# Factorization machine over 50,000 features: x and V interleaved in DRAM, one 34 KB run per partition, three large slots

### What is the reference?

```python
xf = x.astype(V.dtype)
xv = xf @ V
sum_sq = jnp.sum(xv * xv, axis=-1)
sq_sum = xf @ jnp.sum(V * V, axis=-1)
y = g_bias + xf @ bias + (0.5 * (sum_sq - sq_sum))[:, None]
```

### Which lines change?

The host now writes, for each of 48 chunks of eight tiles and each partition, eight rows of x (32 KB) and behind them eight rows of V (2080 bytes) in one run, which is padded to a pitch of 35,072 bytes. The V in a run belongs to the next chunk; the V of the first chunk is loaded alone, and the last run carries the V of the tail. Three slots of 34,848 bytes per partition take the place of eight slots of x and two of V. Conversion, check and products go on in parts of two tiles, out of a ring of six bf16 buffers. A slot is loaded again when VectorE has checked its last part, which is also after it has split the V of the slot. The last chunk comes as V and four parts with a semaphore each; the tail's pieces are contiguous for each partition, and land in slot 0.

```diff
-        x_int = [sb(f"x_int{s}", [P, CHUNK * BATCH], I32) for s in range(BODY_CHUNKS)]
-        x_bf = [sb(f"x_bf{s}", [P, CHUNK * BATCH], BF16) for s in range(BODY_CHUNKS)]
-        v_raw = [sb(f"v_raw{s}", [P, GROUP * VB], F32) for s in range(BODY_GROUPS)]
-        w_bf = [sb(f"w_bf{s}", [P, GROUP, WCOLS], BF16) for s in range(BODY_GROUPS)]
+        row_in = [sb(f"row_in{s}", [P, ROW_WORDS], I32) for s in range(SLOTS)]      # SLOTS = 3
+        x_bf = [sb(f"x_bf{s}", [P, CHUNK * BATCH], BF16) for s in range(RING)]      # RING = 6
+        v_first = sb("v_first", [P, V_WORDS], F32)
+        w_bf = [sb(f"w_bf{s}", [P, GROUP, WCOLS], BF16) for s in range(SLOTS)]
...
         @block.sync
-            def load_body(body, first):
-                for k in range(BODY_CHUNKS):
-                    if k % PER_GROUP == 0:
-                        s = k // PER_GROUP
-                        if not first:
-                            sp.wait_ge(w_ready, (body - 1) * BODY_GROUPS + s + 1)
-                        load_v(v_landed, body, s)
-                    if not first:
-                        sp.wait_ge(x_converted, (body - 1) * BODY_CHUNKS + k + 1)
-                    load_x(x_landed, body, k)
+            def load_row(landed, c, s):
+                sp.dma_start(row_in[s][:, :], x_main[c, :, 0:ROW_WORDS]).then_inc(landed[s], 16)
...
+            sp.dma_start(v_first[:, :], v_start[:, :]).then_inc(v_first_landed, 16)
+            for s in range(SLOTS):
+                load_row(row_landed, s, s)
...
+            def reload_row(body, s):
+                sp.wait_ge(x_checked, (body - 1) * BODY_SUBS + (s + 1) * SUBS)
+                load_row(row_landed, body * SLOTS + s, s)
...
+            s = SLOTS - 1
+            sp.wait_ge(x_checked, (CHUNKS - SLOTS) * SUBS)
+            sp.dma_start(row_in[s][:, X_WORDS:ROW_WORDS], x_main[CHUNKS - 1, :, X_WORDS:ROW_WORDS]).then_inc(last_v_landed, 16)
+            for k in range(SUBS):
+                words = slice(k * CHUNK * BATCH, (k + 1) * CHUNK * BATCH)
+                sp.dma_start(row_in[s][:, words], x_main[CHUNKS - 1, :, words]).then_inc(last_sub_landed[k], 16)
+            sp.wait_ge(x_converted, (CHUNKS - SLOTS + 1) * SUBS)
+            for i in range(len(PIECES)):
+                load_piece(piece_landed, i)
...
         @block.scalar
+            def convert(body, s, k, first, last=False):
+                at = s * SUBS + k
+                done = body * BODY_SUBS + at
+                if last and s == SLOTS - 1:
+                    act.wait_ge(last_sub_landed[k], 16)
+                elif k == 0:
+                    act.wait_ge(row_landed[s], (body + 1) * 16)
+                if not first or at >= RING:
+                    act.wait_ge(step_summed, done - RING + 1)
+                    act.wait_ge(x_checked, done - RING + 1)
+                nc.scalar.copy(x_bf[at % RING][:, :], x_sub(s, k)).then_inc(x_converted, 1)
...
         @block.vector
             def body_steps(body, first=False, last=False):
+                for s in range(SLOTS):
+                    c = body * SLOTS + s
+                    nxt = (s + 1) % SLOTS
+                    for k in range(SUBS):
+                        at = s * SUBS + k
+                        check(body * BODY_SUBS + at, at=at)
+                        if k == 0 and not (last and s == SLOTS - 1):
+                            if not first or s >= 2:
+                                dve.wait_ge(step_summed, (c - 1) * SUBS)
+                            split(v_part(s, GROUP), w_bf[nxt], GROUP, prep_step, (c + 1) * PREP_STEPS, w_ready)
+                        elif k == 0:
+                            dve.wait_ge(last_v_landed, 16)
+                            split(v_part(s, TAIL), w_bf_tail, TAIL, tail_prep_step, 0, w_tail_ready)
```

More of the change, by code:

```diff
@@ L24 @@
 CHUNK = 2
-PER_GROUP = GROUP // CHUNK
-BODY_GROUPS = 2
-BODY_CHUNKS = BODY_GROUPS * PER_GROUP
+SUBS = GROUP // CHUNK
+SLOTS = 3
+RING = 6
+BODY_SUBS = SLOTS * SUBS
 TILES = -(-VOCAB // P)
[L29 to L33, removed]
-LAST_ROWS = VOCAB - (TILES - 1) * P
+CHUNKS = TILES // GROUP
+BODIES = CHUNKS // SLOTS
+ALL_SUBS = CHUNKS * SUBS
+TAIL = TILES - CHUNKS * GROUP
+TAIL_ROW = CHUNKS * GROUP * P
+LAST_ROWS = VOCAB - (TILES - 1) * P
+assert CHUNKS % SLOTS == 0 and BODY_SUBS % RING == 0
+X_WORDS = GROUP * BATCH
+V_WORDS = GROUP * VB
+ROW_WORDS = X_WORDS + V_WORDS
+PITCH = -(-ROW_WORDS // 64) * 64
 FULL = TAIL - 1
 PAIRS = [(t, min(2, FULL - t), P) for t in range(0, FULL, 2)]
[L40 to L44, removed]
+PIECES = [(h, *piece) for h in range(HALVES) for piece in (*PAIRS, (FULL, 1, LAST_ROWS))]
+PIECE_AT = [h * TAIL * BANK + t * BANK for h, t, _, _ in PIECES]
+ALL_STEPS = ALL_SUBS + len(PIECES)
+HALF_STEPS = [ALL_STEPS - len(PIECES) // HALVES, ALL_STEPS]
+HALF_0_AFTER = HALF_STEPS[0]
 assert HALVES == 2 and 1 < TAIL <= GROUP and CHUNK * BATCH >= 2 * BANK
+assert ALL_SUBS % RING == 0 and HALVES * TAIL * BANK <= X_WORDS
 WCOLS = 2 * P
@@ L54, with fm_kernel @@
 BF16_256 = 0x4380
[L57 to L67, removed]
+def fm_kernel(nc, x_main, x_tail, x_last, v_start, g_bias, out):
     with ExitStack() as ctx:
@@ L104, in fm_kernel @@
         count_ps = ctx.enter_context(nc.psum_tensor("count_ps", [P, BANK], F32))
-        x_landed = [sem(f"x_landed{s}") for s in range(BODY_CHUNKS)]
-        v_landed = [sem(f"v_landed{s}") for s in range(BODY_GROUPS)]
-        v_tail_landed = sem("v_tail_landed")
+        row_landed = [sem(f"row_landed{s}") for s in range(SLOTS)]
+        last_v_landed = sem("last_v_landed")
+        last_sub_landed = [sem(f"last_sub_landed{k}") for k in range(SUBS)]
+        piece_landed = [sem(f"piece_landed{i}") for i in range(len(PIECES))]
+        v_first_landed = sem("v_first_landed")
         g_landed = sem("g_landed")
@@ L116, in fm_kernel @@
         w_tail_ready = sem("w_tail_ready")
-        chunk_summed = sem("chunk_summed")
+        step_summed = sem("step_summed")
         top_folded = sem("top_folded")
@@ L129, in fm_kernel @@
         flag_ready = sem("flag_ready")
-        wide_x_landed = [sem(f"wide_x_landed{s}") for s in range(BODY_CHUNKS)]
-        wide_v_landed = [sem(f"wide_v_landed{s}") for s in range(BODY_GROUPS)]
+        wide_row_landed = [sem(f"wide_row_landed{s}") for s in range(SLOTS)]
+        wide_piece_landed = [sem(f"wide_piece_landed{i}") for i in range(len(PIECES))]
         wide_x_converted = sem("wide_x_converted")
@@ L146, in half, with x_sub, v_part, piece_in @@
             return t[:, h * BANK:(h + 1) * BANK]
+        def x_sub(s, k):
+            return row_in[s][:, k * CHUNK * BATCH:(k + 1) * CHUNK * BATCH]
+        def v_part(s, n):
+            return row_in[s][:, X_WORDS:X_WORDS + n * VB].bitcast(F32)
+        def piece_in(i):
+            _, _, n, rows = PIECES[i]
+            return row_in[0][0:rows, PIECE_AT[i]:PIECE_AT[i] + n * BANK]
         block = ctx.enter_context(nc.Block())
@@ L170, in load_tail @@
[L170 to L177, removed]
@@ L179, in _ @@
-            load_body(0, True)
-            sp.dma_start(v_raw_tail[:, :], v_tail[:, :]).then_inc(v_tail_landed, 16)
-            sp.dma_start(g_sb[:, :], g_bias[:, :]).then_inc(g_landed, 16)
[L182 to L186, removed]
+            def load_row(landed, c, s):
+                sp.dma_start(row_in[s][:, :], x_main[c, :, 0:ROW_WORDS]).then_inc(landed[s], 16)
@@ new lines, in load_piece @@
+            def load_piece(landed, i):
+                h, t, n, rows = PIECES[i]
+                src = x_tail[h, :, t * BANK:(t + n) * BANK] if rows == P else x_last[h, :, :]
+                sp.dma_start(piece_in(i), src).then_inc(landed[i], 16)
+            sp.dma_start(v_first[:, :], v_start[:, :]).then_inc(v_first_landed, 16)
+            for s in range(SLOTS):
+                load_row(row_landed, s, s)
+            sp.dma_start(g_sb[:, :], g_bias[:, :]).then_inc(g_landed, 16)
+            def reload_row(body, s):
+                sp.wait_ge(x_checked, (body - 1) * BODY_SUBS + (s + 1) * SUBS)
+                load_row(row_landed, body * SLOTS + s, s)
@@ new lines, in _ @@
+            with sp.Fori(1, BODIES - 1) as body:
+                for s in range(SLOTS):
+                    reload_row(body, s)
+            for s in range(SLOTS - 1):
+                reload_row(BODIES - 1, s)
+            s = SLOTS - 1
[4 more added lines that the diff above has]
+                sp.dma_start(row_in[s][:, words], x_main[CHUNKS - 1, :, words]).then_inc(last_sub_landed[k], 16)
@@ L192, in _ @@
             with sp.If(wide > 0):
[L193 to L203, removed]
-                with sp.Fori(1, BODIES) as body:
[L205 to L210, removed]
+                for s in range(SLOTS):
+                    load_row(wide_row_landed, s, s)
+                with sp.Fori(1, BODIES) as body:
+                    for s in range(SLOTS):
+                        sp.wait_ge(wide_step_summed, (body - 1) * BODY_SUBS + (s + 2) * SUBS)
```

(189 more changed lines are left out.)

18 lines of the change are left out of this document (6 added, 12 removed).

### What does the profiler show before the change?

The page is one execution under the profiler, slowest core; times in us unless marked ns, Lnnn a source line. Parts: engine busy times, 40 slices in busy tenths (PEclk is TensorE's granted clock), DMA queues, the critical chain, the costliest instruction groups (busy, mean ns, idle before and its releaser), DMA issues.

```text
span 537.0 us, 6748 instructions
## 1 busy us (share of the span) xinstructions
PE 373.8 (70%) x1556; PEld 140.2 (26%) x1581; DVE 441.0 (82%) x756; ACT 375.5 (70%) x206; POOL 0.2 (0%) x4
## 2 busy tenths in 40 slices
PE   3766777677767777776777677767777776777683
PEld 1322222222222222222222222222222222222232
DVE  6699878887888788878878887888788878888885
ACT  5766776777677767777776777677767777777783
POOL 0000000000000000000000000000000000000000
PEclk9998999999999999999999999999999999999997
DMA  8999999999999999999999999999999999999990
GB/s 345 408 425 419 417 423 420 420 419 420 421 420 418 420 421 421 418 421 420 419 421 421 420 418 421 421 421 419 420 421 421 419 421 420 420 419 421 420 348 5
DMA packets 36822, 217.90 MB, mean 406 GB/s; under 512 B 4272, under 2 KB 4400, under 8 KB 12240
## 3 DMA queue, kind: packets, MB, share of 16 engines
q1 hardware_dynamic: 36816, 217.83, 98.5%
HBM read 217.81 MB, written 0.00 MB: 406 GB/s over the span
## 4 chain that ended last, share of the span: by engine, by line
DMA 87%; ACT 9%; issue 1%; SPq 1%; DVE 1%; PE 0%; ACTq 0%; DVEq 0%
DMA x_int<-x_t 87%; ACT x_bf L225 9%; SPq L154 1%; DVE top_of_row L376 0%; SPq L157 0%; PE acc_hm L448 0%; ACTq L223 0%; DVE xv L363 0%; DVE low_sb L361 0%; PE acc_lc L449 0%; ACT mid_sb L235 0%; DVE top_bits L311 0%; ACTq L224 0%; PE count_ps L465 0%; DVE row_wide L378 0%
## 5 line engine op out<-in xcount | busy, mean ns | idle before, releaser
L225 ACT CAST x_bf<-x_int 128x2048 bf16<-128x2048 int32 (+1 forms) x200 | 371.7, 1860 | 151.7 <-DMA x_int<-x_t 150.9
L424 PE MATMUL acc_hm<-x_bf,w_bf 128*128 128x512 bf16 x767 | 231.9, 384 | 153.6 <-ACT x_bf L225 139.7
L311 DVE TENSOR_TENSOR top_bits<-top_bits,x_bf 128x2048 uint16<-128x2048 uint16 (+1 forms) x200 | 240.2, 1201 | 16.2 <-ACT x_bf L225 0.9
L424 PE MATMUL acc_lc<-x_bf,w_bf 128*128 128x512 bf16 x745 | 224.6, 381 | 0.1
L424 PEld LDWEIGHTS acc_hm<-x_bf,w_bf 128*128 128x128 bf16 x768 | 60.2, 98 | 290.7 <-ACT x_bf L225 228.5
L424 PEld LDWEIGHTS acc_lc<-x_bf,w_bf 128*128 128x128 bf16 x768 | 75.5, 98 | 92.0 <-issue 2.2
L277 DVE CAST w_bf<-v_raw 128x512 bf16<-128x512 f32 x48 | 20.5, 427 | 66.7 <-DMA v_raw<-v_main 66.7
L289 DVE TENSOR_TENSOR w_bf<-v_rest,w_bf 128x512 bf16<-128x512 f32 x48 | 33.2, 693 | 0.0
L282 DVE TENSOR_REDUCE v_sum<-v_sq 128x8 f32<-128x512 f32 (+1 forms) x49 | 33.2, 677 | 0.0
L278 DVE TENSOR_TENSOR v_sq<-v_raw 128x512 f32<-128x512 f32 x48 | 32.9, 685 | 0.0
L280 DVE TENSOR_TENSOR v_rest<-v_raw,w_bf 128x512 f32<-128x512 f32 x48 | 32.9, 685 | 0.0
(11 more groups left out here) (34 smaller groups left out, 19.2 us busy)
## 6 DMA issues: line engine op xcount, KB each, us to landing
x_int<-x_t SPq DMA_DIRECT2D x192, 1024.0 KB, 19.0
v_raw<-v_main SPq DMA_DIRECT2D x48, 260.0 KB, 16.9
x_int<-x_t SPq DMA_DIRECT2D x6, 512.0 KB, 13.8
x_int<-x_t SPq DMA_DIRECT2D x2, 160.0 KB, 10.8
v_raw_tail<-v_tail SPq DMA_DIRECT2D x1, 227.5 KB, 19.2
g_sb<-g_bias SPq DMA_DIRECT2D x1, 0.5 KB, 19.6
out<-y_sb SPq DMA_DIRECT2D x1, 4.0 KB, 1.4
```

The costliest lines, as they stand in the source:

```text
L225: nc.scalar.copy(x_bf[k][0:rows, 0:width], x_int[k][0:rows, 0:width]).then_inc(x_converted, 1)
L311: nc.vector.tensor_tensor(top, top, x_bf[k][0:rows, 0:width].bitcast(U16), ALU.max).then_inc(x_checked, 1)
L424: mm = nc.tensor.matmul(acc[h][:, :], cols, x_bf[k][:, at:at + BANK], start=start, stop=False)
```

### How long did it take before?

| what | before |
|---|---|
| time, median of 3 runs | 539.29 us |
| span of the profiled execution | 537.0 us |
| PE, DVE, ACT busy | 70%, 82%, 70% of the span |
| bytes read from HBM | 217.81 MB |
| mean rate over the span | 406 GB/s |
| share of 16 DMA engines that the input queue took | 98.5% |

### Did it help?

New time over old: 0.9826, so faster.

The kernel after the change takes 530.03 us (median of four runs, 529.69 to 530.43), against 539.4 us before (with one more run of that kernel, four in all): a ratio of 0.9826, 95% interval 0.9812 to 0.984. The profiled execution has a span of 527.6 us.

A forecast was written before the change was run, and what follows sets the result against it. The prediction took the kernel to be bound by its input transfers. From 539.3 us it took 7 us for fewer packets and 0.8 us for the tail, giving 531.5 us, 8 times in 10 between 522 and 542.

The forecast's parts named there:

- Bound by transfers, bytes unchanged: Whole kernel: chain of waits 87% DMA, queue always busy at 420 GB/s in the steady stretch; bytes stay about 218 MB.
- The price of a packet: Input queue: some 1,740 fewer packets for each of 16 engines, at 4 ns each, gives 7 us.
- A price per load or per semaphore: Input queue: no price on a load; only packets counted, from 36,816 to about 9,000.
- Slots come free 12 us after they land, and the queue doesn't run dry: Slot reloads: VectorE's four checks and split free a slot about 12 us after landing, while 21 us of transfers are queued.
- The two ends would gain 0.5 to 1 us: Kernel's ends: tail pieces that are contiguous and issued early add 0.5 to 1 us of gain.
- The strongest way to a slower kernel: Slot reloads: VectorE and slots lag, queue dry 0.3 us at each of 45 reloads, 552 us; chance of slower 0.24.

### Why was the prediction right, and by which two errors?

The prediction was 531.5 us with a range of 522 to 542 us, and the kernel took 530.03 us. The main cause of the gain is as forecast: the kernel is bound by its input stream, and longer runs per partition make that stream faster. With the same slots but x in 8 KB pieces and V loaded apart, the kernel took 543.0 us at 420 GB/s; with x in one run of 32 KB per partition, 533.1 us; with V in the same run, 530.0 us at 428 to 434 GB/s. That is 13.0 us gained by fewer packets for the same bytes; the larger slots and the new tail cost 3.8 us of it. Two terms were mis-sized, and they offset each other.

- **Bound by transfers, bytes unchanged.** Right. The DMA share is 1.00 to 1.02 through the middle both before and after, and 218 MB are read in both.
- **The price of a packet.** The mechanism was right and the size too small. The prediction had 17 ns from the slow last 20 us of the kernel before, mistrusted it because the transfers there are strided and late, and took a quarter, 4 ns for 1,740 packets of each engine: 7 us. Measured were 7.2 ns (V put apart: 3.06 us for 423 packets) and 8.8 ns (x cut in four besides: 9.9 us for 1,128 packets), together 13.0 us. Without the semaphore packets, which had no price, the 7.2 ns are 8.1. The cut to a quarter had no row behind it; a little under a half would have been right. The section "Bandwidth" of the Trainium skill's page "DMA: Bandwidth & Descriptors" gives about 10.5 ns for a packet, from the smallest transfer of its table on another queue. That is the time of a whole transfer over its 64 packets, while the 8 to 9 ns here are time of one engine for each of its own packets of 2 to 8 KB, so the two can't be compared directly. The section "Where 436 GB/s comes from" of the same page of the Trainium skill names a ceiling of 435 GB/s for the 16 ports; no stretch of 100 us here went above 434, which agrees.
- **A price per load or per semaphore.** The prediction put none on a load, and that was right: three more loads for each slot, with 141 more semaphore packets for each engine, changed the time from 543.0 to 543.04 us. It counted semaphore packets like those of data, which these runs don't bear out.
- **Slots come free 12 us after they land, and the queue doesn't run dry.** Right. The reload follows 11.3 us after the landing (chain: landed at 212.3 us, issued again at 223.6 us), and a load lands 19.7 us after its issue though it needs only 10.3 us of transfer. SyncE's long waits on VectorE, 439.5 us in the profile, cost nothing in the middle. Only near the end, from 485 to 490 us, does the DMA share fall to 0.88, about 0.6 us of stream.
- **The two ends would gain 0.5 to 1 us.** Wrong: the end lost about 4 us. This term, which had no row behind it, looked at when the tail's pieces are issued, not at how far the engines are behind when they land. A slot of 34 KB per partition is handed on only when all of it is there, so ScalarE begins its four conversions (7.3 us), and VectorE its four checks and its split, up to a whole slot later than with 8 KB chunks. While data flows that lag is hidden; after the last full slot it isn't. The split of the tail's V (3.8 us) was also moved from the start of the kernel into that stretch. The kernel with the new slots but about as many packets as before shows the cost by itself: its last input landed between 524 and 525 us, as before, and it took 3.8 us longer. Moving the split away from the end brought 527.9 us, with an interval that overlaps that of the change as it stands, though in two traces the stretch from the last full slot to the end is 2.9 us shorter; shortening four checks there brought 527.5 us, clear of it. So VectorE's backlog is 2 to 3 us of the loss. For the rest TensorE is the likely cause: it too works without a pause from 493.0 to 510.5 us, and with the checks shortened, in an execution whose clock was low there, the chain runs through it. How large its part is at the full clock was not isolated.

That the sum came within 1.5 us of the measured time is luck: a gain that was 6 us too small met a loss at the end that wasn't seen. The strongest way to a slower kernel that was named, a queue that runs dry for 0.3 us at each of 45 reloads, didn't happen; its 552 us are 13.5 us on top of 538.5, so they also left out the gain in packets.

### What carries over to other kernels?

When the DMA queue is full all the time, as here, the number of data packets for each engine is a lever even at 8 KB a packet: count them, and take the 8 to 9 ns measured here for each as a first estimate (13 us of 543). But a longer run means that a buffer is handed on later. That lag is free in the middle and is paid once, at the end, by whichever engine is nearly as busy as the stream; here that was VectorE, with TensorE close behind. So move work that can be done early (here the tail's split) off the end, but not ahead of the first load, where it gained nothing (530.14 us against 527.87 us behind the first three slots). To hand on the last slots in smaller parts would be the next thing to try; it wasn't measured here.

### What did the runs show of the hardware that wasn't expected?

TensorE's granted clock fell in the middle, from 1.00 before to 0.91 and 0.92 after in three of the four stretches of 100 us between 100 and 500 us (it was 1.00 in the last), though it does the same work. One-microsecond windows of the kernel after (TensorE's busy us stand first after the length, its clock before the DMA share):

```profile
231.00:232.00 1.00, 1.00 (x5) 0.29 (x3) 0.90 (x2) 0.00 (x0) 0.00 (x0) 1.00 0.97 418
232.00:233.00 1.00, 0.06 (x1) 0.00 (x0) 0.90 (x2) 0.00 (x0) 0.00 (x0) 1.00 0.97 418
...
234.00:235.00 1.00, 0.00 (x0) 0.00 (x0) 0.00 (x0) 1.00 (x2) 0.00 (x0) 1.00 1.13 488
235.00:236.00 1.00, 0.91 (x3) 0.39 (x4) 0.94 (x1) 1.00 (x2) 0.00 (x0) 0.66 1.29 558
236.00:237.00 1.00, 0.78 (x3) 0.30 (x3) 1.00 (x3) 1.00 (x2) 0.00 (x0) 0.50 0.89 383
...
239.00:240.00 1.00, 1.00 (x6) 0.43 (x5) 0.93 (x4) 1.00 (x1) 0.00 (x0) 1.00 1.21 523
```

TensorE pauses for 3.0 us until a slot has landed and its first part is converted; in the window from 236 to 237 us it works at 0.50, the lower of its two levels (1.2 GHz), and from 239 us on it is back at the full clock (2.4 GHz). The pause alone doesn't decide it: between 400 and 500 us the pauses are as long, and the clock stayed at 1.00. One of them, in TensorE's timeline:

```profile
410.52 0.61 PE L422 MATMUL acc_hm<-x_bf,w_bf 128*128 128x512 bf16 x2 [3.02 <-ACT x_bf L224]
```

In the middle the low clock is hidden, as TensorE is busy only 72 to 77 us of 100. After the last full slot it needn't be: in the execution with the short last checks that had 0.57 there, it cost up to 2.8 us by the estimate from its chain.

A load of 260 KB ahead of the first slot delayed that slot by 3.05 us, where its bytes at 420 GB/s are 0.6 us. In the profiled execution the delay stayed to the end; its cause wasn't tried.
